# Layer 0 of a graph network: the shift of the normalisation made by VectorE in one instruction, not by GpSimd in two

## The edit

VectorE makes 1/std ahead of the p rows (`p_out`), no longer behind them. Behind the p rows it makes shift = (mean * -1) * rstd in one `scalar_tensor_tensor`. GpSimd's two products, the tile `minus_mean` and the semaphore `mean_turned` go.

```diff
--- before.py
+++ after.py
@@ -217,7 +217,6 @@
         std = [sb(f"std{i}", [P, 4]) for i in range(2)]
         rstd = [sb(f"rstd{i}", [P, 4]) for i in range(2)]
         shift = [sb(f"shift{i}", [P, 4]) for i in range(2)]
-        minus_mean = [sb(f"minus_mean{i}", [P, 4]) for i in range(2)]
         h_own = [sb(f"h_own{i}", [P, 2, D]) for i in range(2)]
         h_nbr = [sb(f"h_nbr{i}", [P, 2, D + 2]) for i in range(2)]
 
@@ -340,7 +339,6 @@
                     self.dense_done = sem(f"dense_done_{n}")
                 if n == 0:
                     self.stats_done = sem("stats_done")
-                    self.mean_turned = sem("mean_turned")
                     self.std_ready = sem("std_ready")
                     self.rstd_ready = sem("rstd_ready")
                     self.shift_ready = sem("shift_ready")
@@ -611,17 +609,7 @@
                                                     bass.IndirectOffsetOnAxis(gather_at[s.slot][0:rows, j:j + 1], axis=0),
                                                     bounds_check=last_row, oob_is_err=False
                                                     ).then_inc(L0.gathered[s.slot], 16)
-                    t, u = first.back(2), first.back(3)
-                    if t.live():
-                        pool.wait_ge(L0.stats_done, t.n + 1)
-                        pool.tensor_tensor(minus_mean[t.half][:, :], moments[t.half][:, :, MEAN], minus_ones[:, :], ALU.mult
-                                           ).then_inc(L0.mean_turned, 1)
-                        pool.wait_ge(L0.mean_turned, t.n + 1)
-                        pool.wait_ge(L0.rstd_ready, t.n + 1)
-                        if t.has(2):
-                            pool.wait_ge(L0.normed, t.back(2).n + 1)
-                        pool.tensor_tensor(shift[t.half][:, :], minus_mean[t.half][:, :], rstd[t.half][:, :], ALU.mult
-                                           ).then_inc(L0.shift_ready, 1)
+                    u = first.back(3)
                     if u.live():
                         two = bass.ds(u.n * 2, 2)
                         pool.wait_ge(L0.recip_done, u.n + 1)
@@ -1200,6 +1188,12 @@
                                       iota_row[:, :].rearrange("p (a n) -> p a n", a=1).to_broadcast(wide),
                                       slot_node[:, bass.ds(t.n * 2, 2)].rearrange("p (j a) -> p j a", a=1)
                                       .to_broadcast(wide), ALU.is_equal).then_inc(L0.selected, 1)
+                u = first.back(1)
+                if u.live():
+                    dve.wait_ge(L0.std_ready, u.n + 1)
+                    if u.has(2):
+                        dve.wait_ge(L0.normed, u.back(2).n + 1)
+                    dve.reciprocal(rstd[u.half][:, :], std[u.half][:, :]).then_inc(L0.rstd_ready, 1)
                 t = first.back(6)
                 if t.live():
 
@@ -1210,12 +1204,10 @@
                                       ps_out[t.half][:, :].rearrange("p (j f) -> p j f", j=2)[:, :, 0:H],
                                       b1_rows[:, :].rearrange("p (a f) -> p a f", a=1).to_broadcast([P, 2, H]),
                                       ALU.add).then_inc(L0.p_ready, 1)
-                u = first.back(1)
                 if u.live():
-                    dve.wait_ge(L0.std_ready, u.n + 1)
-                    if u.has(2):
-                        dve.wait_ge(L0.normed, u.back(2).n + 1)
-                    dve.reciprocal(rstd[u.half][:, :], std[u.half][:, :]).then_inc(L0.rstd_ready, 1)
+                    dve.wait_ge(L0.rstd_ready, u.n + 1)
+                    dve.scalar_tensor_tensor(shift[u.half][:, :], moments[u.half][:, :, MEAN], -1.0, rstd[u.half][:, :],
+                                             op0=ALU.mult, op1=ALU.mult).then_inc(L0.shift_ready, 1)
                 s = first.back(2)
                 if s.live():
 
```

## The program it belongs to

```python
def sage(h, w_self, w_neigh, b):
    agg = jax.ops.segment_sum(h[src], dst, num_segments=n) * inv_deg
    return h @ w_self + agg @ w_neigh + b
...
h = jnp.maximum(_layernorm(x, axis=-1), 0.0)      # (x - mean) / sqrt(var + 1e-5)
h = jax.nn.relu(sage(h, ws0, wn0, b0))
h = jax.nn.relu(sage(h, ws1, wn1, b1))
h = sage(h, ws2, wn2, b2)
out = x + h
```

## The kernel as it stood

| | us |
|---|---|
| median of 3 executions | 3844.92 (3842.19 to 3845.97) |
| profiled execution, own time | 3841.76 |
| its span | 3840.0 |
| TensorE matmul busy | 3494.8 (91%) |
| VectorE busy | 3341.8 (87%) |
| ScalarE busy | 3084.2 (80%) |
| GpSimd busy | 2566.6 (67%) |

### Its profile

The page is one execution under the profiler, slowest core; times in us unless marked ns, Lnnn a source line. Parts: engine busy times, 40 slices in busy tenths (PEclk is TensorE's granted clock), DMA queues, the critical chain, the costliest instruction groups (busy, mean ns, idle before and its releaser), DMA issues. The chain is left out here.

```text
span 3840.0 us, 100978 instructions
## 1 busy us (share of the span) xinstructions
PE 3494.8 (91%) x22513; PEld 3154.0 (82%) x22513; DVE 3341.8 (87%) x9695; ACT 3084.2 (80%) x8036; POOL 2566.6 (67%) x3691
## 2 busy tenths in 40 slices
PE   1999999999999999999998999999999986776776
PEld 1888888888888888888887989989998976666665
DVE  7999999999999999999986988888888877777777
ACT  4888888888888888888886878878887867777777
POOL 3666666666666666666655777777777767777776
PEclk9999999999999999999998999999999986566665
DMA  2444444444444444444444888888888879999998
GB/s 75 138 143 143 143 144 143 143 143 143 144 143 143 143 143 143 143 143 143 143 143 148 248 241 245 248 244 246 246 245 243 246 215 264 265 264 265 265 264 248
DMA packets 828103, 727.99 MB, mean 190 GB/s; under 512 B 90197, under 2 KB 699613, under 8 KB 827917
## 3 DMA queue, kind: packets, MB, share of 16 engines
q1 hardware_dynamic: 642069, 570.14, 45.9%
q0 software_dynamic: 80336, 104.91, 11.7%
q10 hardware_dynamic: 105600, 51.92, 4.5%
HBM read 451.32 MB, written 361.23 MB: 212 GB/s over the span
## 5 line engine op out<-in xcount | busy, mean ns | idle before, releaser
L1445 PE MATMUL ps_out<-w_hi,hid_hi 128*128 128x512 f32 (+1 forms) x3136 | 1142.5, 364 | 29.2 <-DVE layer_mem L1336 26.1
L610 POOL DMA_INDIRECT loaded_rows<-in_x,gather_at x784 | 907.4, 1157 | 390.2 <-issue 243.0
L1445 PE MATMUL ps_out<-w_hi,hid_lo 128*128 128x512 f32 (+1 forms) x3136 | 1055.1, 336 | 0.0
L1445 PE MATMUL ps_out<-w_lo,hid_hi 128*128 128x512 f32 (+1 forms) x3136 | 1050.1, 335 | 0.0
L646 POOL DMA_INDIRECT layer_mem<-pq_rows,gather_at x784 | 793.1, 1012 | 275.1 <-issue 207.6
L1445 PEld LDWEIGHTS ps_out<-w_hi,hid_hi 128*128 128x128 f32 x3136 | 589.7, 188 | 138.5 <-issue 51.6
L659 POOL DMA_INDIRECT layer_mem<-zy_rows,gather_at x528 | 525.8, 996 | 180.0 <-issue 135.6
L1445 PEld LDWEIGHTS ps_out<-w_hi,hid_lo 128*128 128x128 f32 x3136 | 589.3, 188 | 68.7
L1445 PEld LDWEIGHTS ps_out<-w_lo,hid_hi 128*128 128x128 f32 x3136 | 591.5, 189 | 55.0
L750 ACT ACTIVATE layer_mem<-ps_hid,b_col 128x256 f32<-128x256 f32 x784 | 328.3, 469 | 212.1 <-PE ps_hid L1445 193.9
L837 ACT ACTIVATE layer_mem<-iota_row,triple_node 128x128 f32<-128x128 f32 x1056 | 337.3, 390 | 152.5 <-DVE layer_mem L1378 76.8
(11 more groups left out here) (172 smaller groups left out, 8791.0 us busy)
## 6 DMA issues: line engine op xcount, KB each, us to landing
pq_rows<-layer_mem SPq DMA_DIRECT2D x392, 512.0 KB, 3.2
loaded_rows<-pq_rows SPq DMA_DIRECT2D x392, 256.0 KB
zy_rows<-layer_mem SPq DMA_DIRECT2D x392, 256.0 KB
loaded_rows<-zy_rows SPq DMA_DIRECT2D x264, 192.0 KB
layer_mem<-in_x SPq DMA_DIRECT2D x264, 192.0 KB
out_rows<-layer_mem ACTq DMA_DIRECT2D x264, 192.0 KB
loaded_rows<-in_x SPq DMA_DIRECT2D x392, 128.0 KB, 2.2
loaded_rows<-in_x,gather_at POOLq DMA_INDIRECT x784, 3.1
```

The lines of the kernel that those rows point to most:

```text
L610: pool.indirect_dma_start(raw[s.slot][0:rows, 2 + j, :], None, table, bass.IndirectOffsetOnAxis(gather_at[s.slot][0:rows, j:j + 1], axis=0 ...
L1445: ins = nc.tensor.matmul(o, a, b, start=n == 0, stop=n == len(terms) - 1)
```

## On the chip

New time over old: 1.006, so slower.

The kernel after the change takes 3866.82 us (3862.17 to 3870.47), against 3842.53 us for the kernel before, timed beside it: a ratio of 1.006, with a 95% interval of 1.0049 to 1.0071. It is slower by about 24 us, outside the range of the prediction. At 0.6% it still counts as the same time in the sense of the prediction's chances (a difference under 2%), but not for a reason that the prediction gives.

The account below looks back on a forecast made before the run. The prediction took TensorE to bound layer 0, where alone the change acts. Most of VectorE's added 39 us was to fall into slack, with 2 us put on the total for cat_lo waits: 3,846 us, range 3,837 to 3,855.

Parts of the forecast that it names:

- the prediction's chances: For the whole kernel: 0.07 for faster, 0.75 for the same time and 0.18 for slower.
- TensorE is the bound of layer 0: In layer 0, TensorE is busy for all 400.00 us between 300 and 700 us, at a granted clock of 1.00.
- TensorE's own time: In layer 0, only TensorE's waits for cat_lo and hid_lo, 7.2 us in 1,600 us, were counted as time to regain.
- GpSimd's two products: In layer 0, GpSimd loses both, one 0.44 us long, but is idle over a third of the stretch; inv_degree comes as before.
- VectorE's added work: In layer 0, about 0.1 us a pair, 39 us over 392 pairs, mostly falling into slack; 2 us on the total.
- Twenty to thirty more or longer waits of TensorE for cat_lo: In layer 0 pairs with a search round, cat_lo comes about 0.1 us later; 2 us on the total.
- The way to the slower side: In layer 0, VectorE falls behind across several pairs and a third of its added 39 us reaches TensorE: 3,858 us.

Follow-up runs that it names:

- run 10154: Not a run label: 10154 is the count of matmuls TensorE ran in 1,600 us of layer 0 in the kernel before the change, which took 3842.53 us.

## Review

### Why the prediction was wrong

**The main cause.** The kernel became slower by 24 us because dropping two tiles that were no longer used moved every tile declared behind them, TensorE's operands above all, by 64 bytes per partition in SBUF, the memory that the engines read, and not because of anything in the new instructions. With the change made and two unused tiles put where the dropped ones were, it took 3841.4 us, 1.0002 of the kernel before (0.9992 to 1.0011), which took 3840.91 us beside it. With the old instructions and only the dropped tiles' place changed, it took 3865.59 us, 1.0066. Most of it goes with the cat tiles: two kernels that differ in their place alone took 3864.71 us and 3845.63 us. At the new addresses the 256-column products of layer 0 (ps_hid) start every 119.4 ns and not every 115.5 ns, the 512-column ones (ps_out) every 240.0 ns and not every 237.6 ns, on average over a group, and TensorE has no slack in layer 0 to hide it: in 1,600 us it ran 10023 matmuls where it had run 10154. These are the busy times of that stretch, kernel before:

```profile
300.00:1900.00 1600.00, 1599.30 (x10154) 1431.51 (x10153) 1493.44 (x4282) 1366.21 (x3486) 1002.22 (x1902) 1.00 0.43 143
```

kernel after:

```profile
300.00:1900.00 1600.00, 1599.94 (x10023) 1430.14 (x10022) 1492.03 (x4539) 1346.89 (x3440) 827.64 (x1250) 1.00 0.42 141
```

and the change with the old addresses:

```profile
300.00:1900.00 1600.00, 1599.83 (x10157) 1432.14 (x10157) 1510.90 (x4602) 1365.97 (x3488) 840.95 (x1269) 1.00 0.42 143
```

**TensorE is the bound of layer 0, at the full granted clock: right.** It is also why the loss came through whole: the mean period of a pair rose by 68 ns, over 392 pairs 27 us.

**TensorE's own time was taken as fixed: wrong, and this is the step that failed.** The prediction counted only what TensorE waits for (7.2 us in 1,600 us) and took the rate of its matmuls as given, a term of zero without a reason. The runs showed that term to be the 24 us: the same instructions on the same engine, spaced 3.9 ns and 2.4 ns wider. The diff had the sign of it, a tile taken out of the middle of the list of tiles, and the prediction passed over it.

**GpSimd's two products lie off the path: right.** With the change made and the addresses held, GpSimd's busy time in the stretch fell from 1002.22 us to 840.95 us, the time of the kernel did not move, and GpSimd's wait for inv_degree grew from 139.9 us to 422.1 us.

**VectorE's added work falls into its slack: right, with the term too large.** It was put at 0.1 us a pair. With the addresses held, VectorE's busy time rose from 1493.44 us to 1510.90 us over some 317 pairs, 0.055 us a pair. Twenty to thirty more or longer waits of TensorE for cat_lo were expected, with 2 us of cost; there were 18 waits of 6.3 us in all, against 19 of 5.8 us. The 3,846 us that the prediction gave, all of it for the instructions, stands against 3841.4 us measured for them with the addresses held, inside the stated range.

**The way to the slower side named the wrong cause.** The prediction had VectorE falling behind and TensorE waiting for it, for 3,858 us. In the slower kernel TensorE waits less for cat_lo (3.9 us), and VectorE waits more for TensorE's sums (57.4 us against 43.9 us): the waits point the other way.

### What to carry to other kernels

When an engine that is busy 100% of a stage becomes slower and its waits do not grow, count its instructions in a fixed window and compare the spacing of their starts; a modelled busy time can hide a few ns on each. A change that adds or drops a tile moves every tile allocated behind it: time it a second time with an unused tile that holds the old addresses, before the instructions are blamed or praised. Here two such tiles, 64 bytes per partition together, take back the whole 24 us.

### What the runs showed of the hardware

The rate of the fp32r matmuls of layer 0 depends on where tiles lie in SBUF, their own operands above all, at a granted clock of 1.00 throughout. The 256-column products (ps_hid) were spaced 115.5 to 120.1 ns over the eight kernels measured, the 512-column ones (ps_out) 235.7 to 240.6 ns. ps_out follows mostly the place of hid, its stationary operand (237.6 ns with hid alone put back), and ps_hid mostly that of cat, its moving one (117.1 ns with cat and hid both put back, 120.1 ns with hid alone). Why, and with what period, stays open: every tile behind an unused one moves at once, and with cat and hid both put back ps_hid is still 1.6 ns slower than in the kernel before, though both its own operands lie where they lay. A collision with ScalarE's work does not explain it: over the last six gaps of each ps_hid group the spacing after the change is 119.5 ns while ScalarE is idle and 119.2 ns while it is busy (113.6 and 113.5 ns before). VectorE is hardly ever idle there, and the DMA was not compared, so whether these play a part stays open.

In the Trainium skill, the page "TensorE: Matmul & The Clock Gate", section "Wait — 56ns, not 53.3ns?", gives back-to-back matmuls at the full clock a spacing of N columns at 2.4 GHz plus about 2.5 ns; an estimate from it for 256 columns is 109.2 ns. The 256-column products of this case, each with a weight load of its own, agree with it in neither kernel (115.5 and 119.4 ns), and the measurement decides.

In the Trainium skill, the page "SBUF — State Buffer", section "Operand start alignment", lets an operand start at any multiple of its element's size. All placements here comply, being multiples of 32 bytes apart, and still their times differ by up to 0.7% (3841.4 us against 3867.06 us).

A spacing that widens costs in full only where TensorE is the bound. From 2150 to 3050 us, in layer 1, the kernel before has this row, and the kernel after the next:

```profile
2150.00:3050.00 900.00, 872.66 (x6723) 814.97 (x6723) 798.24 (x2354) 718.92 (x2019) 680.19 (x673) 1.00 0.83 245
```

```profile
2150.00:3050.00 900.00, 879.24 (x6742) 823.75 (x6741) 802.33 (x2361) 721.31 (x2022) 677.85 (x675) 1.00 0.84 246
```

There TensorE was idle for 27 us of 900. After the change its busy time rose to 879.24 us, and it ran no fewer matmuls; from its first neighbour sum into ps_hid to its last, layer 1 took 1,044.9 us before and 1,042.7 us after. This slack has an end: with four unused tiles, where everything lies 64 bytes above its old place, the same stretch took 1,050.5 us.
